# Two sets of weight sums moved ahead of the gathers of gates in GpSimd's order, in a mixture-of-experts kernel

### Which function is being tuned?

```python
x = x + ffn(attention(x, bias, mask, ...))      # x: 16 x 512 x 512, f32
# ffn: 16 experts, 8192 tokens, D = 512, F = 2048, each expert takes its 512 best tokens
probs = softmax(xn @ router_weight.T + router_bias)
_, idx = top_k(logits.T, 512)
xe = xn[idx]
h = gelu(einsum('ecd,efd->ecf', xe, fc1_weight) + fc1_bias)
y = einsum('ecf,edf->ecd', h, fc2_weight) + fc2_bias
gates = take_along_axis(probs.T, idx, axis=1)
output = zeros.at[flat_idx].add(y * gates)       # then divided by the sum of gates of each token
```

### What was edited?

GpSimd's third set of sums (chunk 2, counted from 0), with its wait on `t_ready` (all sums of the first expert's inputs made on VectorE), goes ahead of the first expert's gathers of gates. The sixth set (chunk 5) goes ahead of the second expert's gathers of gates and of the adoption of the first expert's token numbers and gates; the loop that follows begins one chunk later in the first expert. No operation is added or left out, and the later experts keep their order.

```diff
                 fetch_rows(0)
+                pool.wait_ge(t_ready, 8)
+                weight_sums(1, 2, 0)
                 fetch_meta(0)
                 keep_ids(0)
-                pool.wait_ge(t_ready, 8)
-                weight_sums(1, 2, 0)
                 weight_sums(1, 3, 1)
...
                     fetch_rows(e + 1)
                     if first:
+                        weight_sums(2, 5, 1)
                         fetch_meta(1)
                         adopt(0)
                     keep_ids(e + 1)
-                    for q in range(3, Q + 2):
+                    for q in range(4 if first else 3, Q + 2):
                         weight_sums(e * (Q // 2) + (q + 2) // 2, e * Q + (q + 2), q % 2)
```

### Where does the old version spend its time?

One profiled execution on the slowest core, in us unless ns is written; L12 is line 12 of the kernel. 1 busy time (PEld: TensorE's weight loads), 2 busy tenths in 40 slices (PEclk: granted clock), 3 DMA queues, 4 the chain that ended last, 5 costly groups with the idle time before them and its releaser, 6 DMA issues.

```text
span 2030.7 us, 41958 instructions
## 1 busy us (share of the span) xinstructions
PE 1909.7 (94%) x12602; PEld 1698.6 (84%) x12602; DVE 1528.7 (75%) x2356; ACT 1320.7 (65%) x2624; POOL 1224.9 (60%) x1234
## 2 busy tenths in 40 slices
PE   3889999986779999999999999999999999999996
PEld 3778888875678899889989989898999889899995
DVE  5788988874876778777777877777787877777763
ACT  4667777752645766667666666766666676766663
POOL 2678877864045657475566747556674756667461
PEclk9999999997999999999999999999999999999998
DMA  6664444334833435252443525344352524435251
GB/s 256 232 195 139 126 126 137 104 80 136 276 84 110 113 122 140 93 151 88 145 114 119 150 83 150 92 141 114 119 150 83 150 89 144 106 127 141 93 130 32
DMA packets 90254, 263.12 MB, mean 130 GB/s; under 512 B 20593, under 2 KB 22353, under 8 KB 85073
## 3 DMA queue, kind: packets, MB, share of 16 engines
q1 hardware_dynamic: 70866, 211.44, 32.7%
q0 software_dynamic: 17024, 34.19, 8.9%
q10 hardware_dynamic: 2304, 16.78, 2.2%
HBM read 223.47 MB, written 55.60 MB: 137 GB/s over the span
## 4 chain that ended last, share of the span: by engine, by line
PE 66%; DVE 4%; ACT 2%; issue 2%; POOL 1%; DMA 0%; SPq 0%; DVEq 0%; ACTq 0%; POOLq 0%
PE experts_b_a L2237 17%; PE experts_b_y L252 11%; PE experts_b_y L253 11%; PE experts_b_y L254 11%; PE experts_b_b L2237 9%; PE experts_b_c L2237 4%; PE experts_b_turn L2217 1%; ACT experts_h L1747 1%; DVE experts_x_lo L1901 1%; PE experts_b_turn L2226 1%; PE experts_b_c L2226 1%; POOL experts_rows_meta L1556 0%; DVE experts_w_lo L1961 0%; POOL experts_rows L1569 0%; DVE experts_h_lo L1964 0%
## 5 line engine op out<-in xcount | busy, mean ns | idle before, releaser
L252 PE MATMUL experts_b_y<-experts_w_hi,experts_h_hi 128*128 128x512 f32 x1024 | 406.8, 397 | 0.0
L253 PE MATMUL experts_b_y<-experts_w_lo,experts_h_hi 128*128 128x512 f32 x1024 | 404.7, 395 | 0.0
L254 PE MATMUL experts_b_y<-experts_w_hi,experts_h_lo 128*128 128x512 f32 x1024 | 399.6, 390 | 0.0
L1531 POOL TENSOR_TENSOR experts_s_raw<-experts_w_raw 128x256 f32<-128x256 f32 x128 | 135.2, 1056 | 423.7 <-DMA experts_w_raw<-in_w 420.0
L2237 PE MATMUL experts_b_a<-experts_x_hi,experts_w_hi 128*128 (+1 forms) x1024 | 291.1, 284 | 12.2 <-ACT experts_u_copy L1715 6.2
L2237 PE MATMUL experts_b_a<-experts_x_hi,experts_w_lo 128*128 (+1 forms) x1024 | 290.6, 284 | 0.0
L2237 PE MATMUL experts_b_a<-experts_x_lo,experts_w_hi 128*128 (+1 forms) x1024 | 290.4, 284 | 0.0
L254 PEld LDWEIGHTS experts_b_y<-experts_w_hi,experts_h_lo 128*128 128x128 f32 x1024 | 192.7, 188 | 43.3
L2237 PEld LDWEIGHTS experts_b_a<-experts_x_hi,experts_w_hi 128*128 128x128 f32 x1024 | 195.4, 191 | 32.9 <-issue 8.4
L252 PEld LDWEIGHTS experts_b_y<-experts_w_hi,experts_h_hi 128*128 128x128 f32 x1024 | 194.6, 190 | 24.1
L253 PEld LDWEIGHTS experts_b_y<-experts_w_lo,experts_h_hi 128*128 128x128 f32 x1024 | 194.6, 190 | 21.2
(11 more groups left out here) (372 smaller groups left out, 5586.1 us busy)
## 6 DMA issues: line engine op xcount, KB each, us to landing
experts_w_raw<-in_w SPq DMA_DIRECT2D x256, 512.0 KB, 3.4
bias<-in_bias SPq DMA_DIRECT2D x68, 256.0 KB, 3.9
spread_w<-weight_dram SPq DMA_DIRECT2D x34, 512.0 KB, 6.4
xn_dram<-wq_hi ACTq DMA_DIRECT2D x16, 1024.0 KB, 7.1
attend_q_x<-in_x SPq DMA_DIRECT2D x17, 256.0 KB, 2.9
attend_k_x<-in_x SPq DMA_DIRECT2D x17, 256.0 KB, 5.8
xn_dram<-rows_y_xn SPq DMA_DIRECT2D x17, 256.0 KB, 4.4
experts_b_sb<-in_b SPq DMA_DIRECT2D x16, 256.0 KB
```

The costliest lines, as they stand in the source:

```text
L252: nc.tensor.matmul(out, lh, rh, start=first, stop=False)
L253: nc.tensor.matmul(out, lh, rl, start=False, stop=False)
L254: return nc.tensor.matmul(out, ll, rh, start=False, stop=last)
L1531: nc.gpsimd.tensor_tensor(s1, a21, a22, ALU.add).then_inc(s_done, 1)
```

### How fast was the old version?

| what | value |
|---|---|
| time, median of 3 | 2032.74 us (2030.89 to 2033.56) |
| the profiled execution | 2032.58 us, span 2030.7 us |
| TensorE busy | 1909.7 us, 94% of the span |
| VectorE busy | 1528.7 us, 75% |
| ScalarE busy | 1320.7 us, 65% |
| GpSimd busy | 1224.9 us, 60% |
| mean granted clock of TensorE | 0.982 |

### What was predicted before the run?

TensorE was taken to bound the kernel where the change acts. Gaps of 2.70 and 3.46 us plus 3.0 us of slow clock made 9.2 us, less about half a microsecond for contention: 2024.0 us, range 2021.0 to 2028.5.

### Faster or slower?

Run time stayed within half a per cent, down by 0.31%.

The median fell from 2031.86 us (ten executions, 2027.39 to 2037.01) to 2025.56 us (ten executions, 2023.14 to 2028.62). The ratio is 0.9969, 95% interval 0.9957 to 0.9981: 6.3 us less, with an interval of 3.9 to 8.7 us.

What follows compares the result with a forecast made beforehand.

Steps and rivals of the forecast that it cites:

- two gaps of TensorE: First expert, waits for ScalarE's small copy behind the third and sixth chunks' sums: 2.70 and 3.46 us, both should go.
- The price of the clock: Behind the second gap, granted clock 0.50 for 6 us: about 3 us of full-speed work, should go with that gap.
- the contention of GpSimd with VectorE: First chunk's input splits on VectorE beside the third chunk's sums: the engines may slow each other, about half a microsecond off.
- the forecast sum: Gain in the first expert, kept because everything behind is TensorE-bound: 2.70 + 3.46 + 3.0 = 9.2 us.
- The slack of the seventh chunk's sums: First expert, sums still behind the gathers while TensorE arrives earlier: about 2 us of slack remain.
- the way to no gain: Seventh chunk's sums or VectorE's first splits late: gap over 3 us moves one period on, time about 2034 us.

### Why was the prediction right, and where it was off?

The forecast was 2024.0 us, in a range of 2021.0 to 2028.5, and faster. The kernel took 2025.56 us, against 2031.86 before: faster by 6.3 us (3.9 to 8.7), where about 8.7 had been forecast (from the 2032.74 us known then).

**Main cause: two gaps of TensorE, each behind weight sums that GpSimd made late, are closed.** The work on the first expert goes in periods, one for each of its eight chunks, and GpSimd makes sums of a chunk's weights that are rounded on ScalarE one period ahead. Before the change TensorE idled 2.70 and 3.46 us, in the second and the fifth period, for a small ScalarE copy that stood behind the rounding of the third and the sixth chunk's sums, and GpSimd had made them late because four gathers of gates, the first four with their wait of 12.47 us, stood ahead of them. With the order turned the two periods fell from 13.51 to 10.54 us and from 17.65 to 11.45 us, 9.17 us together. The stretch that holds both became 8.99 us shorter in the two profiles. Each move works by itself. With the third chunk's sums alone moved, the gap of the sixth's sums stayed at 3.47 us and the other was gone; with the sixth's alone, the other gap stayed at 2.70 us and the fifth period was 11.44 us.

**The price of the clock was right in kind, and nearly in size.** The forecast put 3.0 us on the fall of the granted clock to 0.50, the 1.2 GHz level, behind the longer gap. That period lost 6.20 us where the wait was 3.46, so 2.74 us were the clock's; with the third chunk's sums alone moved the same period took 16.71 us behind its gap of 3.47, about 1.8 us for the clock. Filling the gap with 26 extra matmuls, the sums as late as before, kept the clock at 1.00 and took the period from 17.65 to 15.20 us. The Trainium skill, in "TensorE: Matmul & The Clock Gate", section "What's actually happening", says that the gate's rate follows how busy TensorE has lately been; the filled gap agrees, with 1.00 against 0.50.

**The step that was mis-sized is the contention of GpSimd with VectorE, where the clock is full.** The forecast took off about half a microsecond because the third chunk's sums now run while VectorE splits the first chunk's inputs, that is, subtracts from each its rounded part. Three of these subtractions took 3.50 us instead of 1.88, and with the sums held back until the splits were done they took 1.88 us again. The first period (from the first product of the experts to ScalarE's first copy of the second chunk) was 12.08 us with the change and 10.46 us in the run with the filled gap, where no sums ran beside the splits: 1.6 us more, both at a clock of 1.00. Against the kernel before it shows as only 0.29 us, since that profile had a slow clock (0.57 in 586 to 590) in the first period and the changed one had not. The Trainium skill, in "GPSIMD Engine Reference", section "Specifications", says that GpSimd's way to SBUF, the on-chip memory, is shared with VectorE, with contention when a VectorE instruction has two SBUF inputs. This trace agrees: the subtractions of two SBUF tensors went from 0.68 to 1.22 us, while an addition with one input in PSUM, where TensorE's products land, kept its 0.41 us beside the last sum.

How much of the 1.6 us the whole time pays is not settled. In three of the four profiles in which no sums ran beside the splits the clock fell in the first period, which took 11.56 to 11.79 us; in the two with the sums beside them it took 12.08 and 12.10, only 0.3 to 0.5 us more, which is the forecast's half microsecond. That the touched stretch came out 8.99 us shorter, close to the forecast 8.7, is therefore in part luck: in the profile before, the slow clock hid 1.3 us of the contention.

At the full-clock price the forecast sum would be 9.2 - 1.6 = 7.6 us, inside the measured interval; at the smaller one it stays near 8.7, its upper edge. What separates either from the 6.3 us of the medians is open: ahead of the first product of the experts the six profiles took 577.40 to 583.90 us, behind ScalarE's first copy of the eighth chunk 1354.7 to 1361.2 us, and the executions of the kernel before spread over 18 us. Nor is it known how often the clock falls in the first periods. With the third chunk's sums alone moved it fell to 0.63 in 592 to 596, behind the waits that the contention lengthens, and the second period took 1.4 us longer than with the whole change, in whose profile it did not fall there.

**The slack of the seventh chunk's sums was smaller than counted.** The forecast saw 2 us left, and named their being late as the way to no gain. ScalarE did wait for them, 0.44 us, as the sums were stretched: the sixth chunk's took 5.77 us instead of 2.89 and the seventh's 4.45 instead of 3.91, while the gathers between them took 7.0 us and, before, 7.3. It did not reach TensorE, as the copy that it needs still waited 0.20 us for TensorE's own product behind the rounding; that is what was left of the 2 us. The gathers that were put later show no cost: the first expert's gates are weighed on VectorE at 616.6 us, before at 616.5, and the second expert's at 676.5 instead of 682.7.

### What carries over to other kernels?

Look in the timeline for what ended each idle stretch of the bounding engine, follow it through the engines in order, and ask whether the thing ahead in the last engine's order is needed sooner than what it holds up. Price such a gap with the slow clock behind it: here 3.46 us of waiting cost 6.20 us. When work is moved into an idle stretch of GpSimd, look at what VectorE does there, since its subtractions of two SBUF tensors took nearly twice as long beside the sums (1.22 us instead of 0.68).

### What did the runs show of the hardware?

The fall of the clock behind a gap is not the same each time. Behind the same gap of 2.70 us the granted clock of TensorE stayed at 1.00 in the kernel before (600 to 606) and fell to 0.70 in 600 to 604 with the sixth chunk's sums alone moved; behind gaps of 3.46 and 3.47 us the period was 17.65 us once and 16.71 us once. Two profiles can thus differ by 0.9 to 1.5 us per gap over the same instructions (the second period was 13.51 us once and 14.96 once). It was also seen behind shorter waits: in the kernel before the clock was 0.57 in 586 to 590, where the last two waits were 1.35 and 0.86 us and none from 573 us on reached 2 us; in the run with the filled gap, with 1.37 and 0.85 us, it stayed at 1.00 (582 to 590).
